# Row fetches of five edge phases, as a loop with copied index columns and as a straight program

**Profile.** How to read it: one execution, slowest core, us unless ns; L and a number is a source line. 1 busy time by engine, 2 the same in 40 slices (tenths; PEclk the granted TensorE clock), 3 DMA queues, 4 the chain that set the end, 5 groups by cost and what they waited for, 6 DMA issues and landing times. The chain is left out here.

```text
span 5384.4 us, 95373 instructions
## 1 busy us (share of the span) xinstructions
PE 3184.5 (59%) x14992; PEld 2194.0 (41%) x15026; DVE 3137.3 (58%) x7176; ACT 2063.3 (38%) x9453; POOL 2637.9 (49%) x3039
## 2 busy tenths in 40 slices
PE   4666644466664997899655546777523333474344
PEld 3555533344443886444222224555421212363223
DVE  5555544666666775232566665555675555556786
ACT  0111112266664775100566655666502222363000
POOL 2777768076764665000577747676516776200000
PEclk9555566699997999899999988999855555576555
DMA  2232333044442333111677755666514444342230
GB/s 55 71 73 72 72 112 117 26 123 121 122 120 70 78 78 122 69 47 39 181 214 214 215 150 162 185 189 189 142 40 120 123 121 121 94 108 63 95 121 13
DMA packets 363555, 598.14 MB, mean 111 GB/s; under 512 B 64247, under 2 KB 250745, under 8 KB 362685
## 3 DMA queue, kind: packets, MB, share of 16 engines
q0 software_dynamic: 117296, 334.91, 23.2%
q1 hardware_dynamic: 198636, 218.98, 13.6%
q10 hardware_dynamic: 47520, 43.27, 2.8%
HBM read 496.30 MB, written 100.61 MB: 111 GB/s over the span
## 5 line engine op out<-in xcount | busy, mean ns | idle before, releaser
L1226 ACT ACTIVATE products<-products 128x128 f32<-128x128 f32 (+1 forms) x3080 | 911.9, 297 | 952.3 <-DVE products L1203 474.4
L1685 PE MATMUL window_sum<-weighted_rows,selection 128*128 128x258 f32 (+1 forms) x4400 | 1041.3, 392 | 280.8 <-ACT weighted_rows L1622 153.3
L1685 PEld LDWEIGHTS window_sum<-weighted_rows,selection 128*128 128x128 f32 x4400 | 835.5, 208 | 486.6 <-ACT weighted_rows L1622 237.9
L763 POOL DMA_INDIRECT src_rows<-h_dram,staged_src x880 | 838.3, 953 | 359.7 <-issue 242.7
L1622 ACT ACTIVATE weighted_rows<-src_rows,logits_conv 128x129 f32<-128x129 f32 x2200 | 692.0, 391 | 356.1 <-DMA src_rows<-v_dram,staged_src 233.1
L1182 DVE TENSOR_TENSOR products<-dst_rows,src_rows 128x258 f32<-128x258 f32 (+1 forms) x1320 | 596.7, 507 | 347.2 <-DMA src_rows<-k_dram,staged_src 151.4
L1226 ACT ACTIVATION_READ_ACCUMULATOR products<-products x3080 | 574.2, 186 | 0.0
L763 POOL DMA_INDIRECT src_rows<-v_dram,staged_src x440 | 433.1, 984 | 187.2 <-issue 85.3
L1162 PE MATMUL dst_rows<-u_table,one_hot 128*128 x2640 | 375.0, 293 | 241.2 <-DVE products L1182 230.4
L1162 PE MATMUL dst_rows<-q_table,one_hot 128*128 x1287 | 351.6, 412 | 257.1 <-DVE products L1182 207.1
L763 POOL DMA_INDIRECT g_rows<-g_dram,staged_src x440 | 418.0, 950 | 174.9 <-issue 119.0
(11 more groups left out here) (415 smaller groups left out, 4774.9 us busy)
## 6 DMA issues: line engine op xcount, KB each, us to landing
slots_dram<-src_rows SPq DMA_DIRECT2D x440, 132.0 KB
src_rows<-slots_dram SPq DMA_DIRECT2D x440, 132.0 KB, 2.1
one_hot<-hot_dram ACTq DMA_DIRECT2D x330, 128.0 KB
mask_all<-mask_dram SPq DMA_DIRECT2D x110, 128.0 KB, 3.0
local_dst<-dloc_dram SPq DMA_DIRECT2D x55, 256.0 KB, 3.5
hot_dram<-one_hot POOLq DMA_DIRECT2D x55, 256.0 KB, 3.6
src_rows<-h_dram,staged_src POOLq DMA_INDIRECT x880
src_lo<-lo_dram SPq DMA_DIRECT2D x55, 256.0 KB, 3.3
```

The source lines that it names most:

```text
L763: nc.gpsimd.indirect_dma_start(rows[:, u, j, 0:width], None, table, bass.IndirectOffsetOnAxis(ap=idx[:, r, 2 * u + j:2 * u + j + 1], axis= ...
L1226: last = nc.scalar.activation(part, part, ACT.Copy, accum_out=k.logits[:, h, ds(2 * U * i + 2 * u + j, 1)])
L1685: last = nc.tensor.matmul(pO[u][:, b, 0:bw], sel[:, u, j, :], msg[:, u, j, b * bw:(b + 1) * bw], start=(j == 0), stop=(j == 1))
```

**Old kernel.**

| what | value |
|---|---|
| time, median of 3 runs | 5365.39 us (5358.9 to 5375.49) |
| span of the profiled execution (no other time of it is given) | 5384.4 us |
| busy time of PE, DVE, ACT, POOL | 3184.5, 3137.3, 2063.3, 2637.9 us |
| fetches from `h_dram`, `g_dram`, `k_dram`, `v_dram` | 880, 440, 440, 440 |
| busy time of these fetches on POOL | 838.3, 418.0, 417.9, 433.1 us |
| index copies, x275 | 57.6 us |

**Computes.**

```python
# layer 0: the largest difference that arrives at a node
h = x @ W_in_w + W_in_b
diff = h[src] - h[dst]
seg_max = jax.ops.segment_max(diff, dst, num_segments=n)
# layer 1: two attention convolutions with 4 heads
alpha = jnp.einsum('ehc,ehc->eh', q[dst], k[src]) / jnp.sqrt(jnp.float32(out_ch))
m = jax.ops.segment_max(alpha, dst, num_segments=n)
alpha = jnp.exp(alpha - m[dst])
s = jax.ops.segment_sum(alpha, dst, num_segments=n)
alpha = alpha / (s[dst] + 1e-16)
out = jax.ops.segment_sum(alpha[..., None] * v[src], dst, num_segments=n)
# layer 2: attention from leaky_relu(x_l[src] + x_r[dst])
# layer 3: attention with one number for each node
```

**Patch.** The loop becomes a straight program of 220 steps with constant semaphore counts. Each fetch takes its index column directly from `src_e`, at an address fixed in the program. The copies, the tile `staged_src` and the two counters `staged` and `passed` of this code are gone. The number, the order, the size and the slots of the fetches are as before, and so are the waits for the slots' readers.

```diff
-        idx = sb("staged_src", [P, REPEAT, 2 * U], I32)
...
-                gather_rows(nc, k, pool, idx, rows, D, k.g_dram, staged, passed, (turned,), gathered)
+                gather_rows(nc, k, pool, rows, D, k.g_dram, (turned,), gathered)
...
-    with pool.Fori(0, ITERS // REPEAT) as n:
-        for r in range(REPEAT):
-            i = n * REPEAT + r
-            nc.gpsimd.tensor_copy(idx[:, r, :], k.src_e[:, ds(2 * U * i, 2 * U)]).then_inc(staged.sem, 1)
-            pool.wait_ge(*staged.done(i + 1))
-            pool.sem_inc(passed.sem)
-            for u in range(U):
-
-                for c in taken:
-                    pool.wait_ge(*c.free(U * i + u + 1, U))
-                if kept:
-                    pool.wait_ge(*kept[u].free(i + 1, 1))
-                pool.sem_inc(passed.sem)
-                for j in range(2):
-                    nc.gpsimd.indirect_dma_start(rows[:, u, j, 0:width], None, table,
-                                                 bass.IndirectOffsetOnAxis(ap=idx[:, r, 2 * u + j:2 * u + j + 1], axis=0)
-                                                 ).then_inc(gathered[u].sem, 16)
+    for s in range(STEPS):
+        i, u = divmod(s, U)
+        for c in taken:
+            pool.wait_ge(*c.free(s + 1, U))
+        if kept:
+            pool.wait_ge(*kept[u].free(i + 1, 1))
+        for j in range(2):
+            nc.gpsimd.indirect_dma_start(rows[:, u, j, 0:width], None, table,
+                                         bass.IndirectOffsetOnAxis(ap=k.src_e[:, 2 * s + j:2 * s + j + 1], axis=0)
+                                         ).then_inc(gathered[u].sem, 16)
```

More of the change, by code:

```diff
@@ L613, in edge_max_phase @@
         pO = [pb(f"picked{p}") for p in range(2)]
-        staged, turned, scanned, back, moved, selected, summed, added, passed = (k.count(n, a) for n, a in (
-            ("src_staged", 0), ("rows_turned", U), ("max_scanned", U), ("max_turned_back", U),
-            ("max_moved", U), ("selection_made", 0), ("window_summed", U), ("window_added", U), ("pool_passed", 0)))
+        turned, scanned, back, moved, selected, summed, added = (k.count(n, a) for n, a in (
+            ("rows_turned", U), ("max_scanned", U), ("max_turned_back", U),
+            ("max_moved", U), ("selection_made", 0), ("window_summed", U), ("window_added", U)))
         gathered = [k.count(f"rows_gathered{u}", 0, 32) for u in range(U)]
@@ L741, in edge_max_phase, with gather_rows @@
         k.close(STEPS, turned, scanned, back, moved, selected, summed, added)
-        k.close(ITERS, staged, passed)
         k.close(ITERS, *gathered, *masked)
-def gather_rows(nc, k, pool, idx, rows, width, table, staged, passed, taken, gathered, kept=()):
-    with pool.Fori(0, ITERS // REPEAT) as n:
-        for r in range(REPEAT):
-            i = n * REPEAT + r
-            nc.gpsimd.tensor_copy(idx[:, r, :], k.src_e[:, ds(2 * U * i, 2 * U)]).then_inc(staged.sem, 1)
-            pool.wait_ge(*staged.done(i + 1))
-            pool.sem_inc(passed.sem)
-            for u in range(U):
-                for c in taken:
-                    pool.wait_ge(*c.free(U * i + u + 1, U))
-                if kept:
-                    pool.wait_ge(*kept[u].free(i + 1, 1))
-                pool.sem_inc(passed.sem)
-                for j in range(2):
-                    nc.gpsimd.indirect_dma_start(rows[:, u, j, 0:width], None, table,
-                                                 bass.IndirectOffsetOnAxis(ap=idx[:, r, 2 * u + j:2 * u + j + 1], axis=0)
-                                                 ).then_inc(gathered[u].sem, 16)
+def gather_rows(nc, k, pool, rows, width, table, taken, gathered, kept=()):
+    for s in range(STEPS):
[8 more added lines that the diff above has]
+                                         ).then_inc(gathered[u].sem, 16)
 def edge_conv_out_phase(nc, k):
@@ L1125, in edge_logits_phase @@
         pU = [ctx.enter_context(nc.psum_tensor(k.own(f"dst_rows{n}"), [P, banks, 512], F32)) for n in range(4)]
-        staged, picked, read, made, dotted, passed, act_passed = (k.count(n, a) for n, a in (
-            ("src_staged", 0), ("dst_rows_picked", 0), ("edge_rows_read", U), ("products_made", 0),
-            ("logits_made", U), ("pool_passed", 0), ("act_passed", 0)))
+        picked, read, made, dotted, act_passed = (k.count(n, a) for n, a in (
+            ("dst_rows_picked", 0), ("edge_rows_read", U), ("products_made", 0),
+            ("logits_made", U), ("act_passed", 0)))
         gathered = [k.count(f"rows_gathered{u}", 0, 32) for u in range(U)]
@@ L1147, in _ @@
             def _(pool):
-                gather_rows(nc, k, pool, idx, rows, width, table, staged, passed, (read,), gathered, kept)
+                gather_rows(nc, k, pool, rows, width, table, (read,), gathered, kept)
             @block.tensor
@@ L1569, in edge_sum_phase @@
         pO = [ctx.enter_context(nc.psum_tensor(k.own(f"window_sum{p}"), [P, banks, 512], F32)) for p in range(U)]
-        staged, selected, weighed, summed, added, passed, act_passed = (k.count(n, a) for n, a in (
-            ("src_staged", 0), ("selection_made", U), ("rows_weighed", U), ("window_summed", U), ("window_added", U),
-            ("pool_passed", 0), ("act_passed", 0)))
+        selected, weighed, summed, added, act_passed = (k.count(n, a) for n, a in (
+            ("selection_made", U), ("rows_weighed", U), ("window_summed", U), ("window_added", U),
+            ("act_passed", 0)))
         if table is not None:
@@ L1585, in _ @@
                 def _(pool):
-                    gather_rows(nc, k, pool, idx, rows, width, table, staged, passed, readers, arrived)
+                    gather_rows(nc, k, pool, rows, width, table, readers, arrived)
             if on_pool:
@@ L1709, in edge_sum_phase @@
             k.close(STEPS, pool_weighed)
-        if table is not None:
-            k.close(ITERS, staged, passed)
         k.close(ITERS, *arrived)
```

**Predicted.** It took GpSimd, which issues the row fetches, to bound the five edge phases. Savings of 240 to 265 us, with 26 us counted as lost to readers, left some 225 us: 5365 - 225 = 5140 us, between 5095 and 5230 us.

**After the run.** Run time went down by 4.8%.

After the change the kernel takes 5105.7 us (median of four runs, 5098.8 to 5115.3) against 5364.9 us before: 259 us less, a ratio of 0.9516 with a 95% interval of 0.9500 to 0.9531. GpSimd issues the same fetches; the copies are gone, and the time between fetches is shorter.

What follows compares the result with a forecast made beforehand.

Steps and rivals of the forecast that it cites:

- What bounds the five phases: In the five edge phases GpSimd, which issues the row fetches, sets the pace; a shorter GpSimd round should shorten each phase.
- The saving of a round: Start of each eight-fetch round: removing the index copy saves 0.88 us, 48 us in 55 rounds; value phase 0.96 us, 53 us.
- The gap of 0.30 us between fetches: On GpSimd, between a fetch and the next: the 0.30 us stays after the change.
- The rare gap of 2.15 us: On GpSimd between fetches: rare before; used as the size of a code-supply gap, 1.85 us extra each if frequent.
- the way to the other side: Straight program short of code every eight fetches: 509 us more against 250 us saved, about 5625 us; slower had chance 0.08.
- The loss in the value phase: In the phase fetching value rows, faster issue meets slot readers more often; half its gain, 26 us, counted as lost.

**Why the prediction was right, and where its steps were off.**

The main cause: before each round of eight fetches GpSimd's sequencer, which takes up its instructions in order, stood at a semaphore increment that waited for the copy just made, and then needed 0.75 us from its last instruction until the fetch started. The straight program has no such wait, its sequencer stays ahead, and that way is hidden behind the fetch that still runs. The number that shows it: in a straight program with the copy put back, one semaphore increment of its own that carries the wait for the copy took the kernel from 5184 to 5323 us (0.9646 to 0.9911 of the time before), and the gap behind the copy from 0.27 to 0.81 us.

**What bounds the five phases.** The prediction took the engine that issues the fetches as the bound. That held: in each phase the time from first to last fetch fell by 45 to 58 us, 260.5 us in all, and the kernel's median by 259 us.

**The saving of a round.** Worked out as the copy of the index columns plus the gap behind it less the gap between two fetches, 0.20 + 0.98 - 0.30 = 0.88 us, 48 us in 55 rounds. The gaps came out just so: 0.30 us at the start of a round too after the change, and a round of the running maxima takes 10.0 us. The prediction said "takes the copy out" without asking what the 0.98 us were made of, and the sum didn't need it. The runs divide the 0.88 us in three. The copy, with the wait carried by the fetch itself: 0.21 + 0.27 - 0.30 = 0.18 us. The wait put on an increment of its own, so that the sequencer stands still: 0.53 us more. The loop's instructions between that wait and the fetch: 0.17 us more. Over the five phases, each from its first to its last fetch: 2791 us without copies, 2856 us with the copy, 3003 us with the wait on its own increment, 3051 us as before. The loop with no copy (it fetches the same 40 columns in every pass) took 5108 us as a kernel, and the loop with its copies made a round ahead 5148 us, so loop, registers and copies are cheap (40 us or so for the copies) as long as nothing holds the sequencer.

The Trainium skill, Perfetto Trace Analysis, "Sequencer-only Instruction (DRAIN, etc)", says that for such an instruction the sequencer itself sits out the semaphore wait, and only after that takes the next one; "DMA Instruction — SWDGE (GPSIMD)" says that a fetch is pushed into a wait queue with its semaphore wait, which frees the sequencer. The traces agree: where the increment carries the wait the sequencer passed at 252.1 us, behind the copy that ended at 252.04 us, and where the fetch carries it 5.2 us ahead of the copy.

**The gap of 0.30 us between fetches** was taken to stay. It did, in every kernel.

**The rare gap of 2.15 us** was only used for the way to the other side: a straight program that runs short of code. There was none of that; the gaps went away. Each phase had two, so five phases give 5 x 2 x 1.85 = 18.5 us, and this term was missing from the sum. They are not the loop's: the loop without copies shows none, and the straight program with the wait on its own increment has them. But the change only hid them. In the kernel before, from one slot's increment to the next the sequencer takes 1.1 to 1.2 us when nothing holds it (medians of the step from a round's first slot to its second), and 3.73 to 3.82 us at four places in each phase, 108 fetches apart. After the change it takes 3.64 or 3.65 us at the same four places, in the three phases in which its rows show every slot. First the place of the 2.15 us gap before, then the same fetch of the first logits phase after:

```profile
L761 POOLq EVENT_SEMAPHORE  x2: 17/17/17, 242.5 to 246.2; - x2
```

```profile
L751 POOLq EVENT_SEMAPHORE  x2: 17/17/17, 1149.6 to 1153.2; - x2
```

In the first the engine had run dry, and the pause shows as a gap. In the second the sequencer was 3.2 us ahead of the fetches and is still 2.0 us ahead behind the pause, and the fetches go on every 0.30 us. Of the four places in the kernel before, two lie at the start of a round and show; two lie in its middle, where the sequencer is some 3.6 us ahead. What the pause is stays open.

**The loss in the value phase** was the step that was mis-sized: half of that phase's gain, 26 us, was counted as lost to readers. The phase fell by 45.0 us, where the 0.96 us of a round (52.8 us) and two rare gaps (3.7 us) make 56.5 us, so some 11 us were lost. Waiting for readers did grow. Beyond the usual gap, seven waits made 8 us before; after, nine gaps of 1.92 to 4.32 us make 23 us, 15 us more. They stand about 52.8 us or 40 fetches apart, which is one pass of the readers' loops. The timeline of all engines after, without the rows that play no part:

```profile
3125.75 0.94 POOL L753 DMA_INDIRECT src_rows<-v_dram,src_e  x1 [0.30 <-issue]
3127.66 0.42 DVE L1627 TENSOR_TENSOR selection<-iota_row,dloc_e 128x256 f32<-128x256 f32 x1 [6.43 <-issue]
...
3128.01 0.48 DVE L1634 TENSOR_SCALAR weighted_rows<-src_rows,logits_conv 128x129 f32<-128x129 f32 x2
...
3129.26 0.94 POOL L753 DMA_INDIRECT src_rows<-v_dram,src_e  x1 [2.57 <-DVE weighted_rows L1634]
```

DVE does nothing for 6.43 us though nothing shown is waited for, and the four slots did not cover it, so the faster issuer stands for 2.57 us. The kernel before has nine such pauses too, 4.84 to 6.51 us against 5.73 to 7.03 us after, but its slower fetches hid more of them. The Trainium skill, Runtime: NRT & Kernel Launch, "Instruction fetch mechanics", says that a taken branch breaks the sequential prefetch of code, and that execution waits for the target's code where that is not at hand. The spacing of these pauses fits that, but no run here tests it, and for GpSimd's own loop it doesn't show: 5108 us with the loop against 5106 us without.

Together: the missing 18.5 us and the smaller loss (11 us where 26 us were counted) explain why 259 us came where 225 us were forecast, which puts the measured 5105.7 us only 11 us above the lower end of the range, 5095 us. The way to the other side, code that runs short, didn't show at all.

**What to carry to other kernels.**

Where the engine that issues sets the pace, look at what holds its sequencer, not only at what the engine executes: a wait that is not yet reached costs little when the working instruction carries it, and 0.5 us a time here when it stands on a semaphore instruction of its own. Two cures are worth trying before a long program: make the small preparation a round ahead (5148 us here, with the loop kept), or remove it (5108 us with the loop kept, but with the same 40 columns fetched in every pass). And when an issuer gets faster, look at the pauses of its readers, since the slots that covered them before may no longer do so.

**What the runs showed of the hardware that was not expected.**

- From GpSimd's last sequencer instruction to the start of an indirect fetch 0.75 us pass when the engine has run dry; between fetches that are queued 0.30 us pass.
- GpSimd's sequencer pauses every 108 indirect fetches, four times in a phase, before and after the change (3.73 to 3.82 and 3.64 to 3.65 us from one slot to the next, where 1.1 to 1.2 us is the step when nothing holds it). Where it is held at a fresh wait in each round, two of the four show as gaps of about 2.14 us, 216 fetches apart: in the running maxima at 246.35 and 543.03 us before, and at 243.33 and 534.32 us with the straight program whose wait is on an increment. Loop and straight program pause at the same fetches, which speaks for something that counts fetches, and against the length of the code. That was not tried.
- DVE pauses for 4.84 to 6.51 us before and 5.73 to 7.03 us after in the value phase, at intervals of one pass of its loop.
